# The second step of a pipelined attention kernel, its work in another order

## What was changed

It touches the second step, and gives VectorE a list of its own for it (`second_step`):

- VectorE copies scores ahead of the row maxima of the round before (round 1's maxima come after the copy of round 2, round 2's after that of round 3); the splits of wp and l come later, apart from each other, among the splits of keys and attention, and the demodulation sum comes before the last maxima.
- ScalarE casts wp and l ahead of the exponentials instead of after the second round of them, makes the last exponentials ahead of the third pair's key cast, and waits for both output projections before the query casts, which write where the attention was.
- TensorE makes the first half of the third pair's queries ahead of the second attention, and waits for the split of l only before the modulation.
- GpSimd starts xT_lo of the third pair only after VectorE's copy of round 1, and adds the bias to the first pair's x after the first normalization instead of before it.
- In the first step ScalarE makes the last exponentials ahead of the query casts, and VectorE its second `invert_sum` ahead of the query splits.

```diff
--- before.py
+++ after.py
@@ -452,6 +452,8 @@
             def keep_xT_lo(p):
 
                 pool.wait_ge(xhi_done, p.count(1, 0))
+                if p.k == 2:
+                    pool.wait_ge(s_kept, p.at(-1).count(2 * ROUNDS, 4))
                 nc.gpsimd.tensor_tensor(xT_lo[:, p.slot], xT[:], xT_hi[:, p.slot].bitcast(F32),
                                         ALU.subtract).then_inc(xlo_done, 1)
 
@@ -501,12 +503,12 @@
                     keep_xT_lo(p.at(1))
                 if p.k == 0:
                     square_y()
+                if not ahead:
+                    add_bias(p)
+                normalize(p, 0, range(NC))
                 if p.k == 1:
                     pool.wait_ge(unit_done, DROW + 1)
                     add_bias(p.at(-1))
-                if not ahead:
-                    add_bias(p)
-                normalize(p, 0, range(NC))
                 if back:
                     scale_y(p.at(-1), 0)
                 if not ahead:
@@ -636,34 +638,39 @@
                     return last_step(p)
                 if p.k == 1:
                     keep_partial_rows(DROW)
+                    keep_stage_hi(wp_hi, wp_st, wp_loaded, wp_hi_done)
+                    keep_stage_hi(l_hi, l_stage, l_loaded, l_hi_done)
                 exps(p, 0)
                 if not back:
                     keep_image_rows(VROW)
                 exps(p, 1)
-                if p.k == 1:
-                    keep_stage_hi(wp_hi, wp_st, wp_loaded, wp_hi_done)
-                    keep_stage_hi(l_hi, l_stage, l_loaded, l_hi_done)
                 if not back:
                     square_weights()
                     exps(p, 2)
                     keep_k_hi(p.at(1), 0)
                     keep_k_hi(p.at(1), 1)
                     keep_image(VIMG, vimgT, uvbias)
+                    exps(p, 3)
                     keep_q_hi(p.at(1), 0)
                     keep_q_hi(p.at(1), 1)
-                    exps(p, 3)
                     return
                 exps(p, 2)
+                if p.k == 1:
+                    exps(p, 3)
                 keep_k_hi(p.at(1), 0)
                 keep_aT_hi(p.at(-1), 0)
+                if p.k == 1:
+                    keep_k_hi(p.at(1), 1)
                 keep_aT_hi(p.at(-1), 1)
-                exps(p, 3)
-                keep_k_hi(p.at(1), 1)
+                if p.k > 1:
+                    exps(p, 3)
+                    keep_k_hi(p.at(1), 1)
                 keep_yx_hi(p.at(-1), 0)
                 keep_yx_hi(p.at(-1), 1)
                 if p.k == 1:
                     act.wait_ge(dn_step, 1)
                     nc.scalar.activation(dn_r, dn_u, ACT.Sqrt).then_inc(dn_root, 1)
+                    act.wait_ge(proj_done, p.at(-1).count(2, 2))
                 keep_q_hi(p.at(1), 0)
                 keep_q_hi(p.at(1), 1)
 
@@ -915,27 +922,56 @@
                 keep_k_lo(p.at(1), 0)
                 keep_k_lo(p.at(1), 1)
                 transpose_blocks(p, 0)
+                invert_sum(p, 1)
                 keep_q_lo(p.at(1), 0)
                 keep_q_lo(p.at(1), 1)
                 keep_v(p, 0)
                 keep_v(p, 1)
+
+            def second_step(p):
+
+                keep_scores(p, 0)
+                row_max(p, 0)
+                keep_scores(p, 1)
+                transpose_blocks(p.at(-1), 1)
+                keep_scores(p, 2)
+                row_max(p, 1)
+                keep_scores(p, 3)
+                row_max(p, 2)
+                take_demod_sum()
+                keep_v(p, 0)
+                keep_v(p, 1)
+                row_max(p, 3)
+                invert_sum(p, 0)
+                keep_stage_lo(wp_hi, wp_lo, wp_st, wp_hi_done, wp_lo_done)
+                keep_k_lo(p.at(1), 0)
+                keep_aT_lo(p.at(-1), 0)
                 invert_sum(p, 1)
+                keep_k_lo(p.at(1), 1)
+                keep_stage_lo(l_hi, l_lo, l_stage, l_hi_done, l_lo_done)
+                keep_aT_lo(p.at(-1), 1)
+                transpose_blocks(p, 0)
+                first_residual(p.at(-1), 0)
+                first_residual(p.at(-1), 1)
+                keep_yx_lo(p.at(-1), 0)
+                keep_yx_lo(p.at(-1), 1)
+                invert_demod_root()
+                keep_q_lo(p.at(1), 0)
+                keep_q_lo(p.at(1), 1)
+                transpose_blocks(p, 1)
+                dve.wait_ge(dn_newton, 4)
+                demodulate(p.at(-1), A)
 
             def step(p, back, ahead):
 
                 if not back:
                     return first_step(p)
+                if p.k == 1:
+                    return second_step(p)
                 if not ahead:
                     keep_aT_lo(p.at(-1), 0)
                 for r in range(ROUNDS):
                     keep_scores(p, r)
-                    if p.k == 1 and r == 1:
-                        transpose_blocks(p.at(-1), 1)
-                    if p.k == 1 and r == 2:
-                        keep_stage_lo(wp_hi, wp_lo, wp_st, wp_hi_done, wp_lo_done)
-                        keep_stage_lo(l_hi, l_lo, l_stage, l_hi_done, l_lo_done)
-                    if p.k == 1 and r == ROUNDS - 1:
-                        take_demod_sum()
                     if r == ROUNDS - 1:
                         invert_sum(p, 0)
                         keep_v(p, 0)
@@ -954,13 +990,9 @@
                 keep_k_lo(p.at(1), 1)
                 keep_yx_lo(p.at(-1), 0)
                 keep_yx_lo(p.at(-1), 1)
-                if p.k == 1:
-                    invert_demod_root()
                 keep_q_lo(p.at(1), 0)
                 keep_q_lo(p.at(1), 1)
                 transpose_blocks(p, 1)
-                if p.k == 1:
-                    dve.wait_ge(dn_newton, 4)
                 demodulate(p.at(-1), A, range(2 if p.at(1).k < LAST.k else 1))
 
             def last_step(p):
@@ -1230,18 +1262,21 @@
                 pe.wait_ge(s_kept, p.count(8, 8))
                 if p.k == 1:
                     project_k(p.at(1), 1)
+                    project_q(p.at(1), 0)
                 pe.wait_ge(v_kept, p.count(2, 2))
                 attend(p.at(-1), 1)
                 if p.k > 1:
                     project_k(p.at(1), 1)
                 if p.k == 1:
                     pe.wait_ge(wp_lo_done, 2)
-                    pe.wait_ge(l_lo_done, 2)
                 for b in range(2):
                     project_out(p.at(-1), b)
-                project_q(p.at(1), 0)
+                if p.k > 1:
+                    project_q(p.at(1), 0)
                 project_q(p.at(1), 1)
                 pe.wait_ge(klo_done, p.at(1).count(2, 1))
+                if p.k == 1:
+                    pe.wait_ge(l_lo_done, 2)
                 if p.at(1).k < LAST.k:
                     modulated(p.at(-1), A)
                 else:
```

## What the kernel has to compute

```python
# per batch: x (128, 512), 16 heads of 32; one image key and value ahead of the 128 of the words
qkv = x @ c_attn_w + c_attn_b
k, v = concat([cond @ uk_w.T + uk_b, k_word]), concat([cond @ uv_w.T + uv_b, v_word])
scores = where(causal, q @ k.T / sqrt(32), -10000) + mask
x = x + (softmax(scores) @ v) @ c_proj_w + c_proj_b
# modulated linear layer on x, taken as (512, 128), w of (512, 512)
w = scale * weight * cond[:, None, :]
w = w * rsqrt(sum(w * w, axis=in) + 1e-8)
x = x + (w @ x.reshape(512, 128)).reshape(128, 512)
```

## The kernel as it stood

| | |
|---|---|
| time, median of 3 runs | 347.43 us (345.91 to 347.91) |
| the profiled execution's own time | 350.64 us |
| span of the profiled core (slowest of 8) | 348.8 us |
| spans of the cores | 338.6 to 348.8 us |
| TensorE (PE) busy | 310.3 us (89%) |
| VectorE (DVE) busy | 275.0 us (79%) |
| ScalarE (ACT) busy | 181.6 us (52%) |
| GpSimd (POOL) busy | 128.4 us (37%) |
| chain that ended last | PE 40%, DVE 28%, DMA 13%, issue 5%, ACT 4% |

### Profiler output for the unedited kernel

One profiled execution on the slowest core, in us unless ns is written; L12 is line 12 of the kernel. 1 busy time (PEld: TensorE's weight loads), 2 busy tenths in 40 slices (PEclk: granted clock), 3 DMA queues, 4 the chain that ended last, 5 costly groups with the idle time before them and its releaser, 6 DMA issues.

```text
span 348.8 us, 7859 instructions; the slowest of 8 cores (338.6 to 348.8 us)
## 1 busy us (share of the span) xinstructions
PE 310.3 (89%) x2916; PEld 268.6 (77%) x2916; DVE 275.0 (79%) x847; ACT 181.6 (52%) x700; POOL 128.4 (37%) x119
## 2 busy tenths in 40 slices
PE   6889998392999949999999999999999996987896
PEld 5873896281899838988798789887988895775786
DVE  0636898969798975789968996899689964998663
ACT  3536666175563845319641974098309831475320
POOL 2000052701369041843294228513851373065110
PEclk9896999876799989999999999999999997899999
DMA  7999064739059594659076838691859076700103
GB/s 180 321 282 298 16 137 143 158 140 212 30 140 203 143 239 144 175 165 258 34 209 202 182 137 252 198 236 56 247 177 257 2 223 201 181 2 1 62 0 122
DMA packets 22902, 55.50 MB, mean 159 GB/s; under 512 B 2336, under 2 KB 5280, under 8 KB 20688
## 3 DMA queue, kind: packets, MB, share of 16 engines
q1 hardware_dynamic: 22864, 55.00, 57.2%
HBM read 36.09 MB, written 18.91 MB: 158 GB/s over the span
## 4 chain that ended last, share of the span: by engine, by line
PE 40%; DVE 28%; DMA 13%; issue 5%; ACT 4%; SPq 1%; DVEq 0%
DVE S L758 12%; DMA pT<-p_blocks 7%; DVE S L747 6%; DMA p_blocks<-pB 5%; PE att L1005 5%; PE att L1006 5%; PE att L1007 5%; PE B L1005 3%; PE B L1006 3%; PE B L1007 3%; PE A L1005 3%; ACT S L560 3%; PE A L1007 3%; PE A L1006 3%; DVE pB L775 2%
## 5 line engine op out<-in xcount | busy, mean ns | idle before, releaser
L560 ACT ACTIVATE S<-S,nmax 128x129 f32<-128x129 f32 x256 | 99.3, 391 | 72.9 <-DVE nmax L758 72.8
L464 POOL TENSOR_TENSOR S<-S,rz 128x512 f32<-128x512 f32 x62 | 71.1, 1175 | 98.2 <-DVE rz L766 98.2
L758 DVE CUSTOM_DVE_ANT_0 S<-S,maskb 128x129 f32<-128x129 f32 x256 | 86.4, 402 | 3.5 <-issue 0.2
L1005 PE MATMUL att<-xT_hi,w_hi 128*128 128x256 f32 x180 | 53.2, 295 | 0.9 <-DVE w_lo L708 0.9
L1006 PE MATMUL att<-xT_lo,w_hi 128*128 128x256 f32 x180 | 52.1, 289 | 0.0
L1007 PE MATMUL att<-xT_hi,w_lo 128*128 128x256 f32 x180 | 52.0, 289 | 0.0
L560 ACT ACTIVATION_READ_ACCUMULATOR S<-S,nmax 128x1 f32 x256 | 48.1, 188 | 0.0
L747 DVE TENSOR_TENSOR S<-att,causal_scale 128x1032 f32<-128x1032 f32 x32 | 39.2, 1225 | 4.6 <-issue 3.7
L1005 PEld LDWEIGHTS att<-xT_hi,w_hi 128*128 128x128 f32 x180 | 35.8, 199 | 4.3 <-issue 2.9
L1006 PEld LDWEIGHTS att<-xT_lo,w_hi 128*128 128x128 f32 x180 | 35.7, 199 | 0.2
L1007 PEld LDWEIGHTS att<-xT_hi,w_lo 128*128 128x128 f32 x180 | 35.7, 198 | 0.0
(11 more groups left out here) (151 smaller groups left out, 747.9 us busy)
## 6 DMA issues: line engine op xcount, KB each, us to landing
p_blocks<-pB SPq DMA_DIRECT2D x14, 1024.0 KB, 4.7
pT<-p_blocks SPq DMA_DIRECT2D x56, 256.0 KB, 5.7
xin<-in_x SPq DMA_DIRECT2D x8, 512.0 KB, 8.9
vrow<-v_rows SPq DMA_DIRECT2D x8, 512.0 KB, 6.6
xT<-in_xt SPq DMA_DIRECT2D x7, 512.0 KB, 10.4
out<-xb SPq DMA_DIRECT2D x7, 512.0 KB, 8.8
S<-in_wqkv SPq DMA_DIRECT2D x4, 512.0 KB, 8.5
pT<-in_ukT SPq DMA_DIRECT2D x1, 1024.0 KB, 12.2
```

Source lines behind the costliest of these rows:

```text
L464: nc.gpsimd.tensor_tensor(s, s, rz[:, b, heads].unsqueeze(2).to_broadcast([P, HC, P]), ALU.mult).then_inc(norm_done, 1)
L560: last = nc.scalar.activation(S[b][:, h, :], S[b][:, h, :], ACT.Exp, bias=nmax[:, b, h:h + 1], scale=-1.0, accum_out=zsum[:, b, h:h + 1])
L758: last = nc.vector.tensor_tensor_reduce(out=S[b][:, h, :], in0=S[b][:, h, :], in1=maskb[:, p.slot, b, :], scale=1.0, scalar=HIGHEST, op0=A ...
L1005: nc.tensor.matmul(out_ap, l_h, r_h, start=(first and i == 0), stop=False)
```

## On the chip

The kernel now needs 2.9% less time.

The changed kernel takes 338.87 us (median of 5 runs, 335.66 to 353.37) against 347.91 us (345.91 to 348.24); the ratio is 0.9705, with a 95% interval of 0.9642 to 0.9769. Beside the kernel before on another chip it was 337.79 us against 348.77 us, ratio 0.9667 (0.9599 to 0.9734). In some executions the cores of a die show a lower granted clock and the whole takes some per cent longer; the ratios and their intervals leave such executions out, the medians do not. The profiled execution took 335.82 us, its slowest core 333.9 us. In the profile of before, core 1, the slowest (348.8 us), was 8.5 us over the median of the other cores, 5.3 us of it in its third step, so the two are compared over all cores here: the spans' mean went from 341.6 to 331.2 us.

What follows compares the result with a forecast made beforehand. VectorE was taken to pace the second step up to about 92 us, sharing it with TensorE afterwards. Lost time of 2.2 + 3.1 = 5.3 us gave 347.4 - 5 = 342.5 us, range 339.5 to 346.5 us.

Steps and rivals of the forecast that it cites:

- VectorE's lost time in the second step: Second step: 2.2 us beside GpSimd's xT_lo pass plus 3.1 us waiting for wp's cast, 5.3 us to be regained.
- The xT_lo pass costs a maximum 2.2 us: Second step: GpSimd's pass holds one VectorE row maximum; moved behind round 1's copy, beside a block transpose, it returns 2.2 us.
- The bias addition costs VectorE its 2.2 us again: Second step: GpSimd's bias addition, moved behind the normalization, was expected to cost VectorE 2.2 us there again.
- VectorE's amount of work stays: Second step: VectorE does the same work, so only its lost time shortens the step, 2.2 + 3.1 = 5.3 us.
- The early casts of wp and l: Second step: ScalarE's casts, about 4 us, fill its idle time before the exponentials, giving 3.07 us; new waits 0.5 us or so.
- TensorE's 12.7 us of waits: Second step: TensorE waits 6.0 us for round 1's copy and 6.7 us for the demodulation sum; these do not set the gain.
- The later steps keep the shift: After the second step: the same chain of transpose, block store and block load should keep the gain, 347.4 - 5 = 342.5 us.
- The way to the slow side: Second step's end: later projection delays residuals, modulation and query splits by 3 us, giving 350.4 us; chance of slower 0.07.

## Looking back

### Why the prediction was right in direction and short in size

The forecast was 342.5 us, 5 us faster, from VectorE's lost time in the second step. The kernel became 9 us faster (347.91 to 338.87 us). VectorE does set the pace of that step; its lost time was counted at about half: 5.3 us, where the step became 9.8 us shorter (52.3 to 42.5 us in the median of the cores).

**The main cause.** Row maxima on VectorE no longer run under GpSimd's passes. Undisturbed, one starts every 0.21 us (each is recorded at 0.28 us, overlapping the next); beside a GpSimd instruction one takes about as long as that instruction does, 1.05 us beside a normalization, 2.4 us beside the xT_lo pass or the bias addition. In the second step the 32 maxima took 16.3 us and now take 7.2 us, 9.1 us less, on every core. Three parts of the change share it, each read from a run in which it alone was undone:

- With the first step's old order the maxima take 9.6 us and the step 44.7 instead of 42.5 us: there GpSimd's second normalization of the first pair ends too late, and three maxima of the first round lie under it.
- With GpSimd's old list they take 11.5 us and the step 45.1 us: the xT_lo pass and the bias addition hold one maximum each.
- With the small reciprocal that releases the next normalization ahead of the last maxima again, they take 11.9 us and the step 46.0 instead of 42.0 us (the kernel 342.13 instead of 337.79 us, a difference of totals that is only just within the noise).

The three add up to 2.4 + 4.3 + 4.7 = 11.4 us; the bias addition (2.2 us) is in both of the last, as it then falls on maxima either way, and without it the sum is 9.2 us. The changed order pays 1.4 us of it back, mainly since the wp split (3.13 instead of 2.36 us) and a small key split (1.26 instead of 0.75 us) now lose more beside GpSimd: VectorE's busy time in the step fell by 7.7 us (45.4 to 37.7 us). The other 2 us of the step's gain are waits (6.9 to 4.8 us).

The Trainium skill states this in "SBUF — State Buffer", section "SBUF: two separate sides": VectorE and GpSimd share one pair of ports under an exclusive lock, which a VectorE instruction with two SBUF inputs needs against a GpSimd instruction that reads SBUF, and the later one is blocked in full. The traces agree: the maxima, with two SBUF inputs, took 2.41 us beside a pass of 2.39 us; the block transpose, with one, kept its 2.30 us beside a pass of 2.40 us, and the score copy, whose scores come from PSUM, its 1.17 us beside a normalization (1.22 us elsewhere).

**Point by point.**

- *The xT_lo pass costs a maximum 2.2 us, and its move gives that back.* Right. With it and the bias addition back in their old places, two maxima took 2.41 and 2.47 us again.
- *The bias addition costs VectorE its 2.2 us again in its new place.* Wrong. There it meets a small key split and costs about 1.1 us (1.26 us, where the undisturbed split takes 0.16 us); the kernel before already lost 0.6 us on that split, which took 0.75 us there.
- *VectorE's amount of work stays, and the step is shortened by its lost time, 2.2 us beside the xT_lo pass and 3.1 us of waiting.* This is the step that failed: maxima held by other GpSimd work were put at nothing. The kernel before shows them, two groups of four normalizations, 4.1 and 4.3 us long, over three maxima each, 4.9 us together. On core 2 of before, both:

```profile
57.29 1.17 DVE L747 TENSOR_TENSOR S<-att,causal_scale 128x1032 f32<-128x1032 f32 x1
...
57.45 4.14 POOL L464 TENSOR_TENSOR S<-S,rz 128x512 f32<-128x512 f32 x4 [7.48 <-DVE rz L766]
...
58.61 1.04 DVE L758 CUSTOM_DVE_ANT_0 S<-S,maskb 128x129 f32<-128x129 f32 x1
...
59.57 1.12 DVE L758 CUSTOM_DVE_ANT_0 S<-S,maskb 128x129 f32<-128x129 f32 x1
...
84.20 4.26 POOL L464 TENSOR_TENSOR S<-S,rz 128x512 f32<-128x512 f32 x4 [17.91 <-DVE rz L766]
...
85.18 0.29 DVE L758 CUSTOM_DVE_ANT_0 S<-S,maskb 128x129 f32<-128x129 f32 x1
...
85.39 1.12 DVE L758 CUSTOM_DVE_ANT_0 S<-S,maskb 128x129 f32<-128x129 f32 x1
```

  The forecast gave no price to the swaps in the first step and to the later reciprocal; each releases GpSimd work of 4 us, and its place decides what that work falls on. The step's gain adds up from these 4.9 us, 4.3 us for the two long passes (2.15 us each), 1.4 us paid back elsewhere and 2.0 us less waiting: 4.9 + 4.3 - 1.4 + 2.0 = 9.8 us, as measured.
- *The early casts of wp and l give 3.07 us less 0.5 us or so of new waiting.* Nearly right: 2.6 us were forecast, and VectorE's time without work in the step went from 6.9 to 4.8 us. With the casts back behind the exponentials the step is 2.8 us longer and the kernel takes 341.11 instead of 337.79 us (again only just within the noise); VectorE does not wait for wp then, but 4.8 us for a key cast that stands behind them.
- *TensorE's 12.7 us of waits are worth nothing by themselves.* Borne out as far as it was tried. TensorE starts the first attention at 69.7 us, even earlier than the 75 us forecast; but with the score copies behind the maxima again, rounds 2 and 3 come 1.6 to 1.8 us later and the step is 41.8 against 42.0 us. The most visible part of the change, copies ahead of maxima, is not the part that pays. The demodulation sum's earlier place and the earlier third-pair queries on TensorE were not tried alone. TensorE's granted clock in the step rose from 0.84 to 0.96, which was not in the forecast; it cannot have made the 7.7 us less of VectorE's busy time, only shorter waits, and how much waiting it spared is open.
- *The later steps keep the shift.* Right for the most part. The third step begins 11.2 us earlier (110.1 to 98.9 us in the mean of the cores: 9.6 us from the second step, 1.6 us from the first; the spans are 10.3 us shorter). The 1.6 us from the first step were not in the forecast, and they are uncertain: in eight profiles with the new first step the second one starts between 56.0 and 57.1 us, in the two with the old one at 57.5 and 57.8 us. Fourth, fifth and sixth steps last 35.4 us in both kernels; the third is 0.9 us longer in the median of the cores, and on every core four of its maxima are stretched to 1.1 us instead of three (0.8 us more). The seventh is 0.9 us longer too; why was not found out.
- *The way to the slow side, residuals and query casts too late behind the projection.* It did not come as a loss, but it shows. On core 0 VectorE waits 2.0 us for the second projection, and on cores 0, 1, 4 and 5 it is without work for 6.0 to 7.0 us and the step takes 43.2 to 44.4 us; on the other four it is 3.7 us and 41.6 to 41.9 us.

### What to carry to other kernels

When VectorE paces a step, compare each of its instructions of one shape with the shortest of that shape, and look at what GpSimd ran beside the long ones; the sum of the differences is what a new order can give back, and here it was 9.1 us, where the forecast counted on 2.2 us of it. More is left: 32 undisturbed maxima take 7.2 us, so all 256 would take some 57 us (an estimate from the second step), and the changed kernel spends 77.5 us on them; each of the steps from the fourth to the seventh still has three that take 1.1 us. Then place GpSimd's passes by the tiny instruction or semaphore that releases them, so that they fall on block transposes, copies out of PSUM and waits instead of on a run of short two-input instructions. Before praising a reordering by its most visible part, undo that part alone.

### What the runs showed of the hardware

Consecutive GpSimd instructions each held a VectorE maximum in turn: three behind four normalizations (1.05 us apart), then one for the bias addition. In these rows VectorE got in between two of them for one instruction, not more. So the loss is counted in GpSimd instructions, not in overlapped time, and it works both ways: beside the wp split the four normalizations took 5.87 us instead of about 4.1 us.

One or two cores of most profiled executions had a third step of 39 to 42 us instead of 35 to 38 us; core 1 of before had 40.7 us with a wait of 4.6 us of TensorE for the load of the transposed blocks. As the metric is the slowest core, this moves a total by as much as several of the variants did. What delays those loads on single cores was not found out.
